# Attention scores in half rows, 788 to an eviction, and the router folded into two products, in a vision transformer layer of 64 images

**Trace summary.** How to read it: one execution, slowest core, us unless ns; L and a number is a source line. 1 busy time by engine, 2 the same in 40 slices (tenths; PEclk the granted TensorE clock), 3 DMA queues, 4 the chain that set the end, 5 groups by cost and what they waited for, 6 DMA issues and landing times.

```text
span 2032.6 us, 67165 instructions
## 1 busy us (share of the span) xinstructions
PE 1788.2 (88%) x19494; PEld 1462.2 (72%) x19495; DVE 1610.4 (79%) x4636; ACT 1284.5 (63%) x2724; POOL 1332.5 (66%) x2244
## 2 busy tenths in 40 slices
PE   2479999999999999999999999998711399999998
PEld 2458787878787777778787878776411299988997
DVE  4578999999999999999999999997338666665664
ACT  0157777676767676777777676765222277766765
POOL 4356767676767677676767676763258467776775
PEclk9779999999999999999999999998555599999999
DMA  6022222231222222222222121210044111111110
GB/s 139 22 55 55 66 50 70 48 72 48 69 50 65 55 61 59 57 63 54 65 50 69 48 72 48 69 35 25 10 136 126 48 49 55 56 51 50 52 54 25
DMA packets 129558, 119.51 MB, mean 59 GB/s; under 512 B 11180, under 2 KB 123087, under 8 KB 129365
## 3 DMA queue, kind: packets, MB, share of 16 engines
q1 hardware_dynamic: 117102, 97.36, 20.2%
q0 software_dynamic: 12384, 21.21, 3.0%
HBM read 87.40 MB, written 35.59 MB: 61 GB/s over the span
## 4 chain that ended last, share of the span: by engine, by line
PE 83%; issue 6%; DVE 5%; DMA 2%; POOL 1%; ACT 1%; SPq 1%; POOLq 0%; DVEq 0%; ACTq 0%
PE ps L626 13%; PE ps L1401 9%; PE ps L1417 8%; PE ps L602 8%; PE ps L668 7%; PE ps L734 7%; PE ps L653 7%; PE ps L609 6%; PE ps L693 2%; PE ps L694 2%; PE ps L678 2%; PE ps L775 2%; PE ps L755 2%; PE ps L774 1%; DMA gb<-in_gr_dram 1%
## 5 line engine op out<-in xcount | busy, mean ns | idle before, releaser
L971 DVE TENSOR_REDUCE mx<-ps 128x2 f32<-128x394 f32 x768 | 410.4, 554 | 28.2 <-PE ps L734 27.9
L484 ACT ACTIVATE pt<-ps 128x394 f32<-128x394 f32 x768 | 356.1, 494 | 75.0 <-PE ps L653 69.0
L626 PE MATMUL ps<-wfs,xs 121*128 121x193 f16 x3072 | 307.3, 251 | 14.1 <-DVE xs L925 12.2
L385 POOL TENSOR_TENSOR qks<-qk,qks 128x192 f16<-128x192 f32 x256 | 154.3, 623 | 225.8 <-ACT qks L510 225.8
L626 PEld LDWEIGHTS ps<-wfs,xs 121*128 121x128 f16 x3072 | 271.9, 99 | 25.5 <-issue 14.6
L653 PE MATMUL ps<-q2t,kms 128*128 128x197 f16 x1536 | 247.5, 249 | 9.0 <-ACT pt L484 2.2
L734 PE MATMUL ps<-kms,qt 128*128 128x394 f16 x768 | 237.8, 337 | 4.9 <-DVE mx L971 4.8
L1526 DVE TENSOR_TENSOR hl<-hf,hh 128x512 f16<-128x512 f32 x171 | 119.0, 696 | 154.3 <-ACT hh L1323 154.3
L1401 PE MATMUL ps<-xt,w1s 128*128 128x256 f16 x1710 | 200.6, 276 | 1.8 <-issue 1.8
L602 PE MATMUL ps<-wst,t 128*128 128x384 f16 (+1 forms) x1280 | 190.9, 288 | 5.0 <-DVE rb L977 4.9
L1294 POOL DMA_INDIRECT out_dram<-orow,xr x114 | 146.7, 1287 | 65.1 <-issue 51.6
(11 more groups left out here) (245 smaller groups left out, 4554.5 us busy)
## 6 DMA issues: line engine op xcount, KB each, us to landing
xb<-in_xt_dram SPq DMA_DIRECT2D x64, 741.1 KB
xr<-records SPq DMA_DIRECT2D x57, 196.0 KB, 2.5
hp<-hx SPq DMA_DIRECT2D x64, 96.0 KB
hr<-hp SPq DMA_DIRECT2D x64, 96.0 KB
f<-in_L_ffn_w_dram SPq DMA_DIRECT2D x8, 576.0 KB
wr<-in_wr_dram SPq DMA_DIRECT2D x1, 3630.0 KB
hp<-hx SPq DMA_DIRECT2D x64, 51.0 KB
hr<-hp SPq DMA_DIRECT2D x64, 51.0 KB
```

Source lines behind the costliest of these rows:

```text
L385: pool.tensor_tensor(qks[:, 1 - p, t, HEADS * w:HEADS * (w + 1), 1 + w, :], src[:, w, :, :], hi[:, w, :, :], ALU.subtract).then_inc(S["qk_ ...
L484: act.activation(pt[:, kt, 2 * g:2 * g + 2, :].rearrange("p c n -> p (c n)"), ps[:, 2 + u % 2, 0:2 * TOK], ACT.Exp, scale=HD ** -0.5).then ...
L626: last = pe.matmul(ps[:, 6, t * 256:t * 256 + D + 1], xs[:, a, k, t * P:(t + 1) * P], wfs[:, w, k, :], start=(k == 0 and j == 0), stop=(k ...
L971: dve.tensor_reduce(mx[:, q, 2 * g:2 * g + 2], ps[:, u % 2, 0:2 * TOK].rearrange("p (b n) -> p b n", b=2), AX.X, ALU.max).then_inc(S["s_ma ...
```

**Timings so far.**

- time, median of 3 (lowest, highest): 2028.04 us (2026.45, 2033.26)
- profiled execution, its own time: 2034.42 us
- its span, mean granted TensorE clock: 2032.6 us, 0.935 of full
- busy: PE, DVE, ACT, POOL: 1788.2, 1610.4, 1284.5, 1332.5 us
- the turn of the router's input on PE (four transposes, 800.22 to 800.56): 0.34 us
- one smallest ScalarE activation (128x16): 216 ns
- one smallest VectorE operation in the loop (128x2): 0.16 us

**Reference program.**

```python
h = _L0_tok_ref(x, ln_gamma, ln_beta, W, b)                     # patches, norm, embedding
h = concatenate([cls_tok, h], axis=1)                           # 64 x 197 x 192
h = h + attn(layernorm(h))                                      # q, k, v = x @ W_qkv + b_qkv; rope on q, k
#   scores = einsum('bhqd,bhkd->bhqk', q, k) / sqrt(16); probs = softmax(scores); ctx = probs @ v; ctx @ W_out + b_out
h = h + ffn(layernorm(h))
#   probs = softmax(xf @ switch_w + switch_b); routes = argmax(probs); prob_max = max(probs)
#   rank within the expert by prob_max; the first int(1.25 * N / 8) are kept: gelu(x @ w1 + b1) @ w2 + b2, the others pass x
#   out = y * prob_max
```

**Change tried.** The keys lie dense, two heads one above the other on 128 partitions, and each score product takes 64 rows of queries and keys, rows 0 to 63 and 64 to 127 in turn, each into a PSUM bank of its own. A pair of heads gives 4 products of 197 columns in both passes, over two banks, and one reduction or one Exp takes all 788 scores of a row. There is one pair of banks for each pass, so a pass's next products wait for the eviction of the last. The key copies are one of 128 partitions on VectorE, and the second copy of the queries moves from VectorE to ScalarE. The turn of the router's input (`turned`) and its product (`logits`) go; the router's 8 columns are appended to the weights of the values and, through a product prepared once before the loop, to those of the output projection; two small ScalarE scalings, one VectorE addition and one GpSimd product join the parts. The body is still two images. Before the loop a few transposes, products and copies prepare the folded weights.

```diff
-        kms = sb("kms", [P, 2, 6, 2, 256], F16)
+        kms = sb("kms", [P, 2, 6, 256], F16)
...
+                        pool.tensor_tensor(std1[:, p, :], mve[:, 0, :], rstd1[:, :], ALU.mult).then_inc(S["ln1_std"], 1)
...
                 def exps(u):
                     if on_c:
-                        g, kt = u // 2, u % 2
-                        act.wait_ge(S["st_ps"], 12 * c + u + 1)
-                        wait(act, S["ctx_ps"], 3 * (c - 1) + g // 2 + 1)
-                        act.activation(pt[:, kt, 2 * g:2 * g + 2, :].rearrange("p c n -> p (c n)"), ps[:, 2 + u % 2, 0:2 * TOK],
-                                       ACT.Exp, scale=HD ** -0.5).then_inc(S["exp"], 1)
+                        act.wait_ge(S["st_ps"], 6 * c + u + 1)
+                        wait(act, S["ctx_ps"], 3 * (c - 1) + u // 2 + 1)
+                        act.activation(pt[:, :, 2 * u:2 * u + 2, :].rearrange("p k c n -> p c k n"),
+                                       ps[:, 2:4, 0:2 * TOK].rearrange("p c (k n) -> p c k n", k=2), ACT.Exp, scale=HD ** -0.5).then_inc(S["exp"], 1)
...
-                def keys(u):
-                    if on_m:
-                        act.wait_ge(S["k_ps"], 2 * m + u + 1)
-                        wait(act, S["st_ps"], 12 * (m - 1))
-                        act.activation(kms[0:64, p, 3 * u:3 * u + 3, 0, 0:TOK], half6[0:64, 0:3, 0:TOK], ACT.Copy).then_inc(S["k_cpa"], 1)
+                def queries2(u):
+                    if on_c:
+                        act.wait_ge(S["q2_ps"], 2 * c + u + 1)
+                        wait(act, S["st_ps"], 6 * c)
+                        act.activation(q2t[:, 3 * u:3 * u + 3, 0:TOK], half7[:, 0:3, 0:TOK], ACT.Copy).then_inc(S["q2_cp"], 1)
                 def values():
                     if on_m:
                         act.wait_ge(S["v_ps"], m + 1)
                         wait(act, S["ctx_ps"], 3 * (m - 1))
-                        act.activation(va[:, p, :, :, 0:HD], ps[:, 4, 0:2 * D].rearrange("p (t h r) -> p t h r", t=2, r=HD),
-                                       ACT.Copy).then_inc(S["v_cp"], 1)
+                        both = ps[:, 4, 0:2 * (D + EXPERTS)].rearrange("p (t c) -> p t c", t=2)
+                        act.activation(va[:, p, :, :, 0:HD], both[:, :, EXPERTS:].rearrange("p t (h r) -> p t h r", r=HD), ACT.Copy).then_inc(S["v_cp"], 1)
+                        act.wait_ge(S["ln1_std"], m + 1)
+                        wait(act, S["lga"], m - 1)
+                        for t in range(2):
+                            act.activation(near[:, p, t, :], both[:, t, 0:EXPERTS], ACT.Copy, scale=std1[:, p, t:t + 1]).then_inc(S["near"], 1)
...
                 def scores_t(u):
                     if on_c:
-                        g, kt = u // 2, u % 2
-                        pe.wait_ge(S["q2_cp"], 2 * c + (1 if g < 3 else 2))
-                        wait(pe, S["exp"], 12 * c + u - 1)
-                        for i in range(2):
-                            last = pe.matmul(ps[:, 2 + u % 2, i * TOK:(i + 1) * TOK], kms[:, 1 - p, g, i, kt * P:(kt + 1) * P],
-                                             q2t[:, g, 0:TOK], start=True, stop=True)
+                        pe.wait_ge(S["q2_cp"], 2 * c + (1 if u < 3 else 2))
+                        wait(pe, S["exp"], 6 * c + u)
+                        for kt in range(2):
+                            for i in range(2):
+                                r = slice(64 * i, 64 * i + 64)
+                                last = pe.matmul(ps[:, 2 + i, kt * TOK:(kt + 1) * TOK], kms[r, 1 - p, u, kt * P:(kt + 1) * P], q2t[r, u, 0:TOK],
+                                                 start=True, stop=True)
                         last.then_inc(S["st_ps"], 1)
...
-                            o = ps[:, 5, t * D:(t + 1) * D]
-                            pe.matmul(o, t2[:, 0, t * P:(t + 1) * P], wf32[:, 0, 0:D], start=True, stop=False)
-                            last = pe.matmul(o, t2[0:65, 1, t * P:(t + 1) * P], wf32[0:65, 1, 0:D], start=False, stop=True)
+                            o = ps[:, 5, t * NF:(t + 1) * NF]
+                            pe.matmul(o, t2[:, 0, t * P:(t + 1) * P], wf32[:, 0, :], start=True, stop=False)
+                            last = pe.matmul(o, t2[0:65, 1, t * P:(t + 1) * P], wf32[0:65, 1, :], start=False, stop=True)
...
-                            last = stacked(ps[:, 4, t * D:(t + 1) * D], p, t, 2 * D, D)
+                            last = stacked(ps[:, 4, t * NF:(t + 1) * NF], p, t, W_SW, NF)
...
                 def maxima(u):
                     if on_m:
-                        q, g = u // 6, u % 6
                         pe.wait_ge(S["q_cp"], 2 * m + (1 if u < 3 else 2))
-                        wait(pe, S["s_max"], 12 * m + u - 1)
-                        pe.matmul(ps[:, u % 2, 0:2 * TOK], qt[:, g, q * P:(q + 1) * P], kms[:, p, g, :, 0:TOK], start=True, stop=True).then_inc(S["s_ps"], 1)
+                        wait(pe, S["s_max"], 6 * m + u)
+                        for q in range(2):
+                            for i in range(2):
+                                r = slice(64 * i, 64 * i + 64)
+                                last = pe.matmul(ps[:, i, q * TOK:(q + 1) * TOK], qt[r, u, q * P:(q + 1) * P], kms[r, p, u, 0:TOK], start=True, stop=True)
+                        last.then_inc(S["s_ps"], 1)
...
-                def turned():
-                        pe.wait_ge(S["h2"], d + 1)
-                        pe.wait_ge(S["q2_cp"], 2 * upto(d + 2))
-                        pe.wait_ge(S["t2_cp"], d + 1)
-                        turn_full(rec[:, p, :, :], D).then_inc(S["t3_ps"], 1)
-                def logits():
-                    if on_d:
-                        pe.wait_ge(S["t3_cp"], d + 1)
-                        wait(pe, S["route"], 12 * d - 3)
-                        for t in range(2):
-                            o = ps[:, 4, t * EXPERTS:(t + 1) * EXPERTS]
-                            pe.matmul(o, t3[:, 0, t * P:(t + 1) * P], wf32[:, 0, D:NF], start=True, stop=False)
-                            last = pe.matmul(o, t3[0:64, 1, t * P:(t + 1) * P], wf32[0:64, 1, D:NF], start=False, stop=True)
-                        last.then_inc(S["lg_ps"], 1)
...
                 def largest(u):
                     if on_m:
-                        q, g = u // 6, u % 6
                         if u == 0:
                             wait(dve, S["m_lo"], m)
-                        dve.wait_ge(S["s_ps"], 12 * m + u + 1)
-                        dve.tensor_reduce(mx[:, q, 2 * g:2 * g + 2], ps[:, u % 2, 0:2 * TOK].rearrange("p (b n) -> p b n", b=2), AX.X, ALU.max).then_inc(S["s_max"], 1)
+                        dve.wait_ge(S["s_ps"], 6 * m + u + 1)
+                        dve.tensor_reduce(mx[:, :, 2 * u:2 * u + 2].rearrange("p q i -> p i q"), ps[:, 0:2, 0:2 * TOK].rearrange("p i (q n) -> p i q n", q=2),
+                                          AX.X, ALU.max).then_inc(S["s_max"], 1)
...
-                            dve.scalar_tensor_tensor(out=lgs[:, t, :], in0=ps[:, 4, t * EXPERTS:(t + 1) * EXPERTS], scalar=rec[:, p, t, D + 1:D + 2],
+                            dve.scalar_tensor_tensor(out=lgs[:, t, :], in0=lga[:, t, :], scalar=rec[:, p, t, D + 1:D + 2],
...
-                        dve.tensor_tensor(rec[:, p, :, 0:D], ps[:, 5, 0:2 * D].rearrange("p (t d) -> p t d", t=2), hr[:, p, :, :], ALU.add).then_inc(S["h2"], 1)
+                        two = ps[:, 5, 0:2 * NF].rearrange("p (t d) -> p t d", t=2)
+                        dve.tensor_tensor(rec[:, p, :, 0:D], two[:, :, 0:D], hr[:, p, :, :], ALU.add).then_inc(S["h2"], 1)
+                        dve.wait_ge(S["near"], 2 * (d + 1))
+                        dve.tensor_tensor(lga[:, :, :], two[:, :, D:NF], near[:, p, :, :], ALU.add).then_inc(S["lga"], 1)
```

More of the change, by code:

```diff
@@ L31 @@
 SCALE = 64.0
-NW = 3 * D
 NF = D + EXPERTS
+W_SW, W_V = 2 * D, 2 * D + EXPERTS
+NW = 3 * D + EXPERTS
 REST2 = REST + 2
@@ L133, in build @@
         wf32 = sb("wf32", [P, 2, NF])
+        wot = sb("wot", [P, 2, D + 1])
+        std1 = sb("std1", [P, 2, 2])
+        near = sb("near", [P, 2, 2, EXPERTS])
+        lga = sb("lga", [P, 2, EXPERTS])
         bsb = sb("bsb", [P, EXPERTS])
@@ L256, in _ @@
             sp.wait_ge(S["wz"], 1)
[L257 to L264, removed]
+            for at, c, n, w, b in ((0, 0, 2 * D, wqkv, bqkv), (W_V, 2 * D, D, wqkv, bqkv), (W_SW, 0, EXPERTS, wsw, None)):
+                sp.dma_start(wstage[:, 0, at:at + n], w[0:P, c:c + n]).then_inc(S["ws_in"], 16)
+                for r in (0, 64):
+                    sp.dma_start(wstage[r:r + 64, 1, at:at + n], w[P:D, c:c + n]).then_inc(S["ws_in"], 16)
+                    if b is not None:
+                        sp.dma_start(wstage[r // 2 + 64:r // 2 + 65, 2, at:at + n], b[c:c + n].rearrange("(a n) -> a n", a=1)).then_inc(S["ws_in"], 16)
+            sp.dma_start(wf32[:, 0, 0:D], wout[0:P, :]).then_inc(S["wf_in"], 16)
+            sp.dma_start(wf32[0:64, 1, 0:D], wout[P:D, :]).then_inc(S["wf_in"], 16)
```

(192 more changed lines are left out.)

23 lines of the change are left out of this document (6 added, 17 removed).

**Outcome.** The edit cost 1.5% of the run time.

The changed kernel takes 2060.26 us (median of 4 runs, 2058.96 to 2063.18) against 2030.65 us of the kernel before in the same comparison: ratio 1.0147, interval 1.0118 to 1.0175. It is 1.5% slower; 1893 us were forecast. One part of the change is not told above: GpSimd's steps were put in another order too.

What follows compares the result with a forecast made beforehand. TensorE was taken to set the pace, VectorE close behind; both fall to about 17.4 us, and with waits a step takes 18.5. 2028 - 138 + 3 gives about 1893 us, range 1845 to 1955.

Steps and rivals of the forecast that it cites:

- ScalarE and GpSimd have room and count only through waits: Image loop: only TensorE (197.9 of 200 us busy) and VectorE (183.7) were taken to set the pace; no size given.
- the joining adds 0.2: VectorE in each step: joining the parts was to add 0.2 us, within 17.4 us busy instead of 19.0.
- half rows: TensorE's score products: 64-row halves side by side were to save up to half of some 4 us, 1.7 expected.
- The strongest way to slower: Halves don't overlap and 2.6 us of evictions stand open on TensorE: 1.2 us more a step, 2105 us; slower had chance 0.05.
- open waits: Image loop: with both engines at 17.4 us and each pass waiting for its own eviction, 18.5 us a step was expected.
- the router's product and turn: TensorE in each step: the router's product, 1.16 us, and its turn, 0.34 us, were to go.
- six reductions of 788: VectorE in each step: twelve reductions of 554 ns become six of about 0.95 us, saving 0.9 us.
- Exp 831 ns: Exp in each step: 12 times 494 ns become six of about 0.77 us, 1.3 us less.
- preparing the weights: Folded weights: preparing them was to add about 3 us to the kernel.
- wider products: TensorE in each step: the wider value and output products were to add 0.1 us.
- forecast 18.5: Image loop: the expected step in us, 2.15 less than before, about 138 us over about 64 full steps.

**Why the prediction was wrong.**

The kernel was forecast at 1893 us, faster with chance 0.93, and took 2060.26, 1.5% slower than before.

**The main cause of the loss** is a collision between VectorE and GpSimd that came with GpSimd's new order. The change moved the small steps on token numbers on GpSimd behind the pixel work, so a 1.84 us addition in SBUF starts right behind the router's rstd, and at that moment VectorE, whose logits need the same rstd, comes to the logits. These two operations on 8 columns took 0.36 us a pair before and 2.04 in the changed kernel, ending with the addition (808.74 and 808.72 us). The reduction of scores behind them came late, TensorE waited 1.28 us for it in every step, and in 10 of 41 steps the granted clock fell to about half behind that wait, for 1.5 us more. Spread over all steps the two are 1.28 and 0.37 us. With the numbers put in front of the additions again, one line, the changed kernel took 1956.18 us: a step went from 21.28 to 19.50 us and the whole from 1.5% slower to 3.9% faster than before. The same move made alone in the kernel before cost 2.6% (2091.37 us), through another SBUF operation of VectorE that then stood inside the same addition.

**The step that failed**, as the prediction put it: "ScalarE and GpSimd have room and count only through waits", and "the joining adds 0.2". It took VectorE's operations at their durations alone. The logits had read PSUM and now read SBUF, and GpSimd's order had changed; neither was looked at for what runs beside it. What the runs showed in its place: the logits take 1.7 us more than their duration alone, and TensorE waits 1.28 us a step behind them. No wait of VectorE is listed for it: the time is inside the operation's own duration, under "busy". That is why VectorE was 180.1 of 200 us busy after the change with less to do.

The Trainium skill, page "SBUF — State Buffer", section "SBUF: two separate sides", has VectorE and GpSimd share one pair of ports, as an exclusive lock that goes to whichever starts first and is held for a whole instruction, taken by VectorE for operations with two SBUF inputs or in a 2-port performance mode. The trace agrees with the holding: 1.9 us for an operation of 0.2. It shows both losers: in the changed kernel VectorE, and in the kernel before GpSimd, whose addition took 2.28 us instead of 1.84 beside a sum of VectorE in SBUF. The recorded starts lay 0.03 to 0.04 us apart in both and do not tell who came first. It agrees also in that operations reading PSUM were not held: a reduction took 0.98 us beside GpSimd's next addition of 1.01 us, and 0.97 elsewhere. With the logits as an operation with a scalar and only one tensor, one of each pair was held just as long (1.07 us in the mean of both, 2059.95 us for the kernel); by the page that would be its second case, but no run here tells which mode the operation ran in. That the port is what is shared was not measured by itself.

**The size of the half rows** was wrong as well. 1.7 us a step were expected from halves running side by side. They do: four products of 197 columns take 0.18 us from start to start where they took 0.34. But the places around a group give some of it back: six transposes take 0.38 us instead of 0.28 in front of one, and the group itself 0.28 unless another such group follows. The array changes its shape there, which fits all the places looked at but was not tested by itself. With all 128 rows in every product, and nothing else changed, the step was 19.88 us instead of 19.50 and the kernel 1976.85 instead of 1956.18. So the term was 0.38 us a step and not 1.7. The Trainium skill, page "TensorEngine Tiling (Array Packing)", section "Key Properties", says that a change of the tiling mode drains the engine; the 0.10 us agree with it. Six of the twelve groups of a step stand alone and six in three pairs, one of them parted by a wait. A group alone between products of full height took 0.03 us more than with full rows, and one pair gave 0.25 of the 0.38 us.

**The strongest way to slower**, as the prediction put it, was the evictions standing open on TensorE because each pass has one pair of banks. That the kernel came out slower doesn't bear it out: with the collision gone, the same banks and the same evictions, TensorE had no listed wait for a reduction. Some time did go into waits of another kind, about as much as the 1.0 us a step that the forecast had left for open waits. With the numbers first TensorE waits on average 0.4 us a step for ScalarE's copy of the queries and 0.1 for VectorE's, 0.87 in all, and was 191 of 200 us busy; in the kernel before 197.9.

**What was right**: the router's product and turn left the step (1.50 us); six reductions of 788 took 970 ns each (0.95 expected) and Exp 831 ns (0.77), less in all than twelve of 554 and 494. The first output projection came 2.4 us later, where 3 us were reckoned for preparing the weights. Without the collision the sum is 20.60 - 1.50 for the router + 0.1 for wider products (the forecast's figure) - 0.38 for half rows, 18.8 us, and 0.7 us more of waits make it the 19.50 that were measured. The kernel of this step length took 1956.18 us, just above the upper end of the range that was given, 1845 to 1955. Its step is 1.0 us longer than the forecast 18.5, and the half rows, 1.3 us short of the forecast, are the largest part that is missing.

**What to carry to other kernels.**

Before an order on VectorE or GpSimd is changed, or an operand moved from PSUM to SBUF, list which long GpSimd operation on SBUF will run beside each SBUF operation of VectorE; put small work where they meet, and look for tiny operations with a large spread of durations, since such a wait stands in no list of waits. Half-row products pay when groups of them stand together: four products fell from 0.34 us to 0.18, but alone between full-height work they gave back 0.1 us in front and 0.1 behind and won nothing.

**What the runs showed of the hardware that was not expected.**

- A VectorE operation of 0.2 us took up to 1.9 us while GpSimd added 121x784 numbers in SBUF, with two SBUF tensors or with one and a scalar column; in reductions and sums with an operand in PSUM no such stretch was seen beside GpSimd's additions (0.98 and 0.55 us, as elsewhere).
- Who loses can turn: in the kernel before GpSimd's addition of 1.84 us took 2.28 beside a VectorE sum in SBUF that began 0.03 us later.
- Two products of the same half in a row, then two of the other, run as fast as halves in turn: 0.18 us for the four in both orders, 1957.23 and 1956.18 us for the kernel.
- A wait of 1.28 to 1.30 us on TensorE stood in all 41 steps, and the lower clock followed it in 10 of them only.
